# Counting scans cut at every node range: 49 of 160 elements in place of seven of 1120

### What is the reference?

```python
# layer 0
agg = jnp.zeros_like(x).at[row].add(edge_attr)          # row = src
h = jnp.concatenate([x, agg, x_with_cond], axis=1)
h = jax.nn.relu(h @ W1.T + b1)
return h @ W2.T + b2
# layer 1
ht = jax.nn.relu(h @ W1 + b1)
msg = jax.nn.sigmoid(w * ht[src] + b_param)
fsum = jax.ops.segment_sum(msg, dst, num_segments=num_nodes)
c = (jnp.log(s / (1.0 - s)) - b_param) / w              # s = clipped fsum
bundle = jnp.concatenate([ht, c], axis=1) @ Wn + bn
```

### Which lines change?

The running count no longer goes on across the seven ranges of a segment: each range has a scan of its own over its 160 columns, so 49 scans a sort. They are dealt out as 25 atoms of two (the last of one), each with a weight of 0.8, in place of seven atoms with a weight of 2.5. As each count begins at zero, the last column is the count of the range itself: it is copied to `cnt` directly, the subtraction of neighbouring ends goes, and the correction of `adj` subtracts one instead of one plus the count before.

```diff
--- before.py
+++ after.py
@@ -67,7 +67,7 @@
 BATCHES = COLS // BATCH
 COLUMN_OPS = 5
 SCAN_ATOM = SEGS
-COUNT_ATOM = 2 * SEGS
+COUNT_ATOM = SCAN_ATOM + -(-NWS // SLOTW)
 PLACE_ATOM = COUNT_ATOM + 2
 SLOT_ATOM = PLACE_ATOM + 9
 TREE_ATOM = SLOT_ATOM + -(-NWS // SLOTW)
@@ -193,7 +193,6 @@
         iota1 = sb("iota1", [P, SW])
         iota2 = sb("iota2", [P, JT, 2], F16)
         iotac = sb("iotac", [P, 2])
-        ex = sb("ex", [P, SEGS * (WSEG + 1)])
         cnt = sb("cnt", [P, NWS])
         toti = sb("toti", [P, NWS], I32)
         totf = sb("totf", [P, NWS])
@@ -341,7 +340,7 @@
             if a < SCAN_ATOM:
                 return 0.75
             if a < COUNT_ATOM:
-                return 2.5
+                return 0.8
             if SLOT_ATOM <= a < TREE_ATOM:
                 return 0.75
             if a < RANK_ATOMS:
@@ -895,7 +894,6 @@
                 return dve.tensor_scalar(o, i, a1, a2, o0, o1) if o1 is not None else dve.tensor_scalar(o, i, a1, a2, o0)
 
             pc = Chain(dve, s_p)
-            pc.mark(dve.memset(ex[:, :], 0.0))
             pc.mark(dve.memset(maskh[:, :, :], 0.0))
             pc.mark(dve.memset(slot2k(dist, 0), 1.0))
             pc.sync()
@@ -990,10 +988,6 @@
             c3 = cum[K, :].rearrange("p (w f) -> p w f", w=NWS)
             p3 = cum[K, :].bitcast(I16).rearrange("p (w f) -> p w f", w=NWS)
 
-            ex3 = ex[K, :].rearrange("p (g e) -> p g e", g=SEGS)
-            ends, before = ex3[:, :, 1:], ex3[:, :, 0:WSEG]
-            cnt3 = cnt[K, :].rearrange("p (g w) -> p g w", g=SEGS)
-            adj3 = adj[K, :].rearrange("p (g w) -> p g w", g=SEGS)
 
             def rank_atom(sig, chain, n):
                 do = chain.mark
@@ -1004,12 +998,12 @@
                     for w in range(n * WSEG, (n + 1) * WSEG):
                         do(ts(m3[:, w, :], win[K, cols], float(w), None, ALU.is_equal))
                 elif n < COUNT_ATOM:
-                    at = slice((n - SCAN_ATOM) * WSEG * COLS, (n - SCAN_ATOM + 1) * WSEG * COLS)
-                    do(dve.tensor_tensor_scan(cum[K, at], msk[K, at], msk[K, at], 0.0, ALU.add, ALU.max))
+                    for w in range((n - SCAN_ATOM) * SLOTW, min((n - SCAN_ATOM) * SLOTW + SLOTW, NWS)):
+                        do(dve.tensor_tensor_scan(c3[:, w, :], m3[:, w, :], m3[:, w, :], 0.0, ALU.add, ALU.max))
                 elif n == COUNT_ATOM:
-                    do(dve.tensor_copy(ends, c3[:, :, COLS - 1].rearrange("p (g w) -> p g w", g=SEGS)))
+                    dve.tensor_copy(cnt[K, :], c3[:, :, COLS - 1]).then_inc(s_cnt, 1)
                 elif n == COUNT_ATOM + 1:
-                    dve.tensor_tensor(cnt3, ends, before, ALU.subtract).then_inc(s_cnt, 1)
+                    pass
 
                 elif n == PLACE_ATOM:
                     dve.wait_ge(s_pre, sig + 1)
@@ -1023,7 +1017,7 @@
                     do(dve.tensor_tensor(adj[K, :], pR[K, 0:NWS], startr[K, :], ALU.add))
                 elif n == PLACE_ATOM + 4:
                     do(ts(toti[:, :], toti[:, :], 7, None, ALU.logical_shift_right))
-                    do(dve.scalar_tensor_tensor(out=adj3, in0=adj3, scalar=-1.0, in1=before, op0=ALU.add, op1=ALU.subtract))
+                    do(ts(adj[K, :], adj[K, :], 1.0, None, ALU.subtract))
                 elif n == PLACE_ATOM + 5:
                     do(dve.tensor_tensor(firstj[:, :], toti[:, :], dec_a[:, 0:NWS], ALU.add))
                 elif n == PLACE_ATOM + 6:
```

### What did one profiled run look like?

How to read it: one execution, slowest core, us unless ns; L and a number is a source line. 1 busy time by engine, 2 the same in 40 slices (tenths; PEclk the granted TensorE clock), 3 DMA queues, 4 the chain that set the end, 5 groups by cost and what they waited for, 6 DMA issues and landing times.

```text
span 2877.5 us, 42646 instructions
## 1 busy us (share of the span) xinstructions
PE 1996.1 (69%) x9239; PEld 1363.9 (47%) x9239; DVE 2165.6 (75%) x5996; ACT 1342.1 (47%) x4292; POOL 1882.0 (65%) x1687
## 2 busy tenths in 40 slices
PE   1468993667766767767977556776777776785785
PEld 0357772454344444344765345444444444443474
DVE  2665555887898898898674588789989989853486
ACT  0133333445545645645225444464564564574554
POOL 1587667777877777774022477777777777777336
PEclk9678886798999899999998779899999999997898
DMA  9898767634633333332656433333323323333243
GB/s 383 231 203 165 154 116 201 150 94 116 149 105 102 88 101 95 90 102 58 200 186 222 157 93 95 101 92 102 98 86 101 99 86 101 98 107 105 60 147 115
DMA packets 181612, 370.58 MB, mean 129 GB/s; under 512 B 32281, under 2 KB 100659, under 8 KB 178818
## 3 DMA queue, kind: packets, MB, share of 16 engines
q0 software_dynamic: 93168, 219.39, 30.5%
q1 hardware_dynamic: 77010, 113.58, 12.3%
q10 hardware_dynamic: 11200, 35.00, 3.1%
HBM read 281.48 MB, written 99.46 MB: 132 GB/s over the span
## 4 chain that ended last, share of the span: by engine, by line
DVE 31%; PE 29%; issue 15%; DMA 10%; POOL 8%; ACT 3%; DVEq 3%; SPq 0%; ACTq 0%; POOLq 0%
PE bank L1376 27%; DVE agg L1138 12%; POOL store L640 6%; DVE oh L1085 5%; DVE store L1081 4%; DMA store<-g_table,idx_all 3%; DVE hits L1079 3%; DMA agg_copy<-agg 3%; DVE cum L1038 2%; DMA msk<-in_dst 2%; DVEq L1138 2%; POOL agg_copy L614 1%; DMA store<-in_edge_attr,idx_all 1%; DVE store L1075 1%; ACT dist L771 1%
## 5 line engine op out<-in xcount | busy, mean ns | idle before, releaser
L1376 PE MATMUL bank<-store,oh 125*128 125x157 f16 (+2 forms) x6770 | 1483.6, 362 | 625.9 <-DVE oh L1085 199.6
L1376 PEld LDWEIGHTS bank<-store,oh 128*128 128x128 f32 (+1 forms) x6770 | 947.8, 164 | 1142.7 <-issue 768.2
L1138 DVE TENSOR_TENSOR agg<-bank,agg 128x256 f32 x1845 | 771.3, 418 | 332.8 <-PE bank L1376 222.4
L640 POOL DMA_INDIRECT store<-g_table,idx_all x785 | 812.1, 1034 | 271.4 <-issue 160.4
L779 ACT ACTIVATE oh<-dist 128x128 f32<-128x128 f32 x1845 | 538.4, 305 | 927.0 <-PE bank L1376 894.5
L640 POOL DMA_INDIRECT store<-in_edge_attr,idx_all x628 | 667.9, 1064 | 203.7 <-issue 123.4
L771 ACT ACTIVATE dist<-iota,nloc_all 128x128 f32<-128x128 f32 x1845 | 582.6, 386 | 61.5 <-DVE idx_all L895 60.6
L614 POOL DMA_INDIRECT agg_copy<-agg x160 | 264.4, 1652 | 176.5 <-ACT agg L735 78.3
L1085 DVE TENSOR_TENSOR oh<-hits,v 125x512 f16<-125x512 f16 x720 | 272.4, 412 | 0.0
L1075 DVE TENSOR_TENSOR store<-iota,ttab 125x628 f16<-125x628 f16 x360 | 170.9, 475 | 97.1 <-PE bank L1376 95.8
L1081 DVE TENSOR_TENSOR store<-iota,jtab 125x820 f16<-125x820 f16 x360 | 206.7, 574 | 0.0
(11 more groups left out here) (189 smaller groups left out, 1459.4 us busy)
## 6 DMA issues: line engine op xcount, KB each, us to landing
agg_copy<-store ACTq DMA_DIRECT2D x4, 6400.0 KB, 38.2
agg<-in_edge_attr SPq DMA_DIRECT2D x39, 512.0 KB, 4.8
store<-in_x SPq DMA_DIRECT2D x72, 256.0 KB, 4.5
agg_copy<-agg_copy POOLq DMA_DIRECT2D x16, 800.0 KB
store<-g_table,idx_all POOLq DMA_INDIRECT x785
store<-in_edge_attr,idx_all POOLq DMA_INDIRECT x628
pre_scratch<-store SPq DMA_DIRECT2D x25, 256.0 KB, 5.1
agg<-agg_copy SPq DMA_DIRECT2D x25, 256.0 KB, 7.3
```

The source lines that it names most:

```text
L640: gp.indirect_dma_start(out=store[:, at % RING * D:(at % RING + 1) * D], out_offset=None, in_=table_dram, in_offset=bass.IndirectOffsetOnA ...
L1138: dve.tensor_tensor(to, pt[n % TB][:, 0:D], to, ALU.add).then_inc(s_acc, 1)
L1376: return pe.matmul(o, l, r, start=start, stop=stop, skip_group_check=skip)
```

### How fast was the old version?

| | us |
|---|---|
| median of 3 runs | 2870.78 (2868.43 to 2883.63) |
| profiled execution, its own time | 2879.28 |
| its span in the trace | 2877.5 |
| VectorE busy | 2165.6 (75%) |
| TensorE matmul busy | 1996.1 (69%) |
| GpSimd busy | 1882.0 (65%) |
| ScalarE busy | 1342.1 (47%) |
| the 63 scans | 156.9 |
| the 1845 adds to `agg` | 771.3 |

### What did the forecast say?

VectorE was taken to bound both gather-and-add stages. Per sort, 3.3 us more scanning against 4.5 us less waiting nets 1.2 us, about 10 us over eight sorts: 2870.8 - 10 = 2861 us, 8 in 10 between 2843 and 2882.

### Did it help?

Run time went down by 1.3%.

The changed kernel takes 2838.41 us (median of 8 runs, 2834.84 to 2840.63) against 2876.49 us for the kernel before in the same runs. The ratio is 0.9868, 95% interval 0.9853 to 0.9883: 38 us less, where 10 were forecast. The profiled execution has a span of 2833.5 us, 44.0 less than the one before.

What follows compares the result with a forecast made beforehand.

Steps and rivals of the forecast that it cites:

- VectorE sets the pace in both gather stages: In the two gather-and-add stages VectorE was taken as the limit, busy 577.4 of 650 us in the first.
- Scanning costs 3.3 us a sort more: VectorE's scanning beside the adds grows from 7 x 2.40 = 16.8 us to 49 x 0.41 = 20.1 us a sort.
- the way named to a slower end: Successive short scans don't overlap, 0.49 us each; scanning grows 7.2 us a sort, giving 2892 us; chance of slower 0.22.
- 16 more waits are hidden, 4.5 us: With 25 atoms between VectorE's adds, about 16 more waits are hidden, each worth 0.28 us: 4.5 us less a sort.
- the 1.2 us forecast for each sort: Net saving in each of the eight sorts beside the adds: 3.3 us more scanning against 4.5 us less waiting.
- The first sort should change little: The first sort, beside the edge sums and outside the eight sorts counted, was expected to change little; no size given.

### Why was the prediction right in direction and too small by a factor of nearly four?

**The outcome and its main causes.** Cutting the counting scans from 1120 to 160 elements and dealing them out as 25 atoms made the kernel 38 us faster (2876.5 to 2838.4 us). Two causes of about the same size are shown. The first: a VectorE scan whose two inputs both lie in SBUF holds up a gather that GpSimd issues during it until the scan ends, and short scans hold gathers up only briefly. With the long scans kept and nothing but their second input moved to PSUM, the kernel took 2854.9 us, 22 us less than before; with that input as a single zero in SBUF it took 2876.9 us, no change. The second: with the scans dealt out in pairs, more of the waits of one add for the one before have work in them. With both kernels' scans reading from PSUM, short and dealt out took 2835.7 us and long 2854.9 us, 19 us more; short scans in the old seven places, both inputs in SBUF, took 2862.5 us, so it is the dealing, 24 us below that, and not the cutting that gives this part. 22 and 19 make 41, against 38 measured: the rest is the 3 us, inside the scatter, by which short scans from PSUM (2835.7 us) differ from the changed kernel. TensorE's granted clock in the profiled executions, 0.888 before and 0.894 after, is not a third cause: it was 0.889 in the kernel that gained 22 us and 0.894 in the one that was 24 us behind.

**"VectorE sets the pace in both gather stages": wrong for the first group of each.** The prediction took this from a window, 640 to 1290 us, that lies almost wholly behind the first group, with VectorE busy 577 of 650 us. The first group of a stage has one add a step and starts with no rows gathered ahead. There each scan held up one gather, to 2.56 us on average instead of 0.95, and TensorE waited for rows. This is the step that failed: the sum had no term for what a VectorE instruction does to an engine that waits for nothing of it. It gave each of these two stretches the same 1.2 us as any other, and they took 10.6 and 8.2 us less. Moving the input to PSUM alone shortened them by 10.1 us each, about 20 of its 22 us. In the other six sorts gathers were held as long, and nothing shows that it cost time: with the input in PSUM those six took as long as with a zero in SBUF, 1319.5 us. The mean gather of 1.03 to 1.06 us against a median of 0.95 stood in the trace before, and so did its lengths beside the scans.

The Trainium skill, "SBUF — State Buffer", section "Who interferes with whom", says that a VectorE instruction with two SBUF inputs contends with a GpSimd instruction that reads SBUF. The runs agree: gathers issued during a scan took 2.50 us with both inputs in SBUF and 0.95 us with one in PSUM. The same section infers, for `tensor_tensor`, that two-input instructions leave descriptor generation alone; for this scan and indirect gather the measurement says otherwise.

**"Scanning costs 3.3 us a sort more": mis-sized a little.** The estimate of 0.49 us for a short scan and 0.41 us from start to start was near. Measured were 0.47 us and 0.39 us (a pair in 0.78 us), so 19.1 us of scanning a sort for 16.9, or 2.2 us more. That short scans would not overlap, the way named to a slower end, did not happen. With the short scans in the old seven places, the six sorts beside groups with two adds a step took 0.8 to 1.6 us more each (1329.0 us in all for 1324.2 before and 1319.5 in the control with a zero in SBUF), about what this term should cost.

**"16 more waits are hidden, 4.5 us": right, but not for all eight sorts.** In a steady group (one with two adds a step) 14 fewer adds follow another add directly (60 for 74), times 0.28 us is 3.9 us. In the first group of each stage, with one add a step, 12 fewer do, and it gives almost nothing: with the scans in PSUM those stretches took 223.1 and 487.4 us with short scans, for 225.3 and 487.9 with long ones.

**A term was missing in the steady groups.** 2.2 less 3.9 gives 1.7 us less for a sort, and sort 7 took 3.6 us less (218.7 to 215.1); the six steady sorts took 4.4 us less each, or 3.6 us less than in the control with a zero in SBUF. In sort 7 VectorE was idle for 4.5 us less, of which 14 hidden waits of 0.20 us are 2.8 us. The waits before adds fell by 4.0 us (17.7 to 14.3 us, and one more of 0.6 us without a shown reason is gone), so those that stayed grew shorter by about 1.2 us. With the dealing alone changed, that group gained 5.6 us where 15 hidden waits explain 4.2. So the 1.2 us forecast for each sort had the right sign, and the six steady sorts gave three times as much or more. That adds come less in bursts, so that TensorE has a bank ready more often, fits this (the adds waited for TensorE 8.3 us with seven blocks of short scans, and 5.3 us dealt out) and was not isolated.

**"The first sort should change little": not quite.** Up to the end of the first sort the trace shows 443.7 and, with PSUM, 445.4 us with the new dealing, 439.1, 441.8 and 438.3 us in three executions with long scans in the old places, and 435.5 us with short scans there. The new dealing lost 2 to 7 us in that stage against long scans and 8 to 10 us against short ones, by one execution of each kernel. The cause was not tried. The removed subtraction was not tried alone; nothing shows that it brought anything.

### What carries over to other kernels?

Look at the spread of an engine's instruction times, not only at their mean: a few that last until an instruction of another engine ends are a hindrance that no semaphore shows. Where GpSimd issues gathers and they can come to limit the pace, keep scans with two SBUF inputs short, or put one input into PSUM; where the gathers have slack, as in six of the eight sorts here, it gains nothing. In a chain of dependent instructions that sets the pace, small pieces of other work in many of its gaps can beat large pieces in few, even when the pieces together take longer.

### What did the runs show of the hardware?

- A gather issued during a VectorE scan with both inputs in SBUF ended 0.75 to 0.85 us after the scan did, in all 56 cases of the kernel before: up to 3.19 us for 0.95 us alone. A gather that started within 0.015 us of the scan's start was not held (14 cases, 0.95 us), and the scan took 2.52 to 2.54 us for 2.48. Between two short scans that follow each other at once GpSimd gets in, and its gathers took 1.13 us on average, 1.23 at most.
- A long scan with its second input in PSUM was not slower (mean 2477 ns for 2491).
- Gathers that started 0.02 to 0.15 us into the 0.57 us comparison that fills `jmov`, a tensor_tensor with both inputs in SBUF, averaged 1.48 us (31 of them, none under 1.24) in the kernel before; those that started as far into an add to `agg`, a tensor_tensor of 0.42 us with one input in PSUM, took 0.95 us (179, longest 1.00). No run isolated it.
- Between 160 and 1120 elements a scan took 2.10 ns an element, (2481 - 467) / 960 from the medians of the two lengths, which leaves 0.13 us fixed.
